# Closing the last counted level of an expert queue behind six token tiles, and adding the second bias on VectorE from tile 7 on

### What does this kernel compute?

```
x = x + gnn(layernorm(x), edges)            # two gathered rows per node, 4 heads of 64 channels
logits = xn @ gate_w + gate_b               # xn = layernorm(x)
top2_vals, top2_idx = top_k(softmax(logits), 2)
per expert e: h = gelu(xn @ W1[e] + b1[e]); y = h @ W2[e] + b2[e]
x = x + sum over the node's two experts of top2_val * y
```

### What was edited?

`PART = 6` closes level 4 after 34 token tiles (28 of groups 0 to 3 and six of group 4) in place of 35, with a second count on TensorE for those six tiles. `READY` ends with 61 in place of 63, and `complete(k)` is 75 for token tiles 0 to 33 in place of 77 for 0 to 34 (token tile 34 keeps 77). The last level's small arithmetic covers three counts (24 columns) before and four (32 columns) after. `EARLY_BIAS` goes from 50 to 7.

```diff
-EARLY_BIAS = 50
+PART = 6
+EARLY_BIAS = 7
...
-    READY = [2 * START[g + 1] - (E - 1) for g in FULL]
     FROM = FULL[-1]
-    CEILS = GROUPS - FROM
+    PARTED = START[FROM] + PART
+    COUNTED = [START[g + 1] for g in FULL[:-1]] + [PARTED]
+    READY = [2 * k - (E - 1) for k in COUNTED]
+    CEILS = GROUPS - FROM + 1
...
+    def row(g):
+        return g if g <= FROM else g + 1
...
     def complete(k):
-        return min(TILES, 2 * START[max(FROM, GROUP[k]) + 1] + E - 1)
+        return min(TILES, 2 * (PARTED if k < PARTED else START[GROUP[k] + 1]) + E - 1)
...
         count_bank = bank[7][:, GT * E:GT * E + E]
+        part_bank = bank[7][:, GT * E + E:GT * E + 2 * E]
...
-                    until = START[FULL[lev] + 1] if lev < NF else NT
-                    for k in range(START[FULL[lev - 1] + 1] if lev else 0, until):
+                    for k in range(COUNTED[lev - 1] if lev else 0, COUNTED[lev] if lev < NF else NT):
                         sp.wait_ge(s_scat[SLOT[k]], 32 * use(k))
...
-                                        filled[:, g, :].unsqueeze(1).to_broadcast([P, m, E]), ALU.add))
-                t.did(dve.tensor_tensor(filled[:, g + 1, :], count_bank, filled[:, g, :], ALU.add))
+                                        filled[:, row(g), :].unsqueeze(1).to_broadcast([P, m, E]), ALU.add))
+                if g == FROM:
+                    t.did(dve.tensor_tensor(filled[:, FROM + 1, :], part_bank, filled[:, g, :], ALU.add))
+                t.did(dve.tensor_tensor(filled[:, row(g + 1), :], count_bank, filled[:, row(g), :], ALU.add))
...
+                if g == FROM:
+                    for i in range(PART):
+                        pe.matmul(part_bank, ones[:, :], both16[:, i, :], start=i == 0, stop=i == PART - 1)
                 for i in range(n_g):
                     ins = pe.matmul(count_bank, ones[:, :], both16[:, i, :], start=i == 0, stop=i == n_g - 1)
```

More of the change, by code:

```diff
@@ L115, in gnn_moe @@
     assert DUMMIES <= GT and WIDTH == HC * D and CAP % P == 0 and P == 2 * DH and KC == 2 and H == 4 and E == 8
-    READY = [2 * START[g + 1] - (E - 1) for g in FULL]
     FROM = FULL[-1]
-    CEILS = GROUPS - FROM
+    PARTED = START[FROM] + PART
+    COUNTED = [START[g + 1] for g in FULL[:-1]] + [PARTED]
+    READY = [2 * k - (E - 1) for k in COUNTED]
+    CEILS = GROUPS - FROM + 1
+    assert FULL == tuple(range(FROM + 1)) and 0 < PART < SIZES[FROM]
+    def row(g):
+        return g if g <= FROM else g + 1
     NF = len(FULL)
@@ L225, in gnn_moe @@
         posi = sb("posi", [P, NT, TOP], I32)
-        filled = sb("filled", [P, GROUPS + 1, E])
+        filled = sb("filled", [P, GROUPS + 2, E])
         filled_i = sb("filled_i", [1, E], I32)
@@ L331, in gnn_moe @@
         count_bank = bank[7][:, GT * E:GT * E + E]
+        part_bank = bank[7][:, GT * E + E:GT * E + 2 * E]
         oh_bank = bank[7][:, 512 - P:512]
         square_bank = bank[7][:, P - 32:P - 32 + D]
-        assert GT * E + E <= P - 32
+        assert GT * E + 2 * E <= P - 32
         def seven_rows(dram, g):
@@ L961, in last_tiles @@
                 A = slice(0, CEILS * E)
-                t.did(dve.tensor_scalar(tdown[:, A], filled[:, FROM + 1:GROUPS + 1, :].rearrange("p l e -> p (l e)"),
+                t.did(dve.tensor_scalar(tdown[:, A], filled[:, FROM + 1:GROUPS + 2, :].rearrange("p l e -> p (l e)"),
                                         1.0 / P, (P / 2 - 0.5) / P, ALU.mult, ALU.add))
@@ L1141, in back @@
                 if g == LAST:
-                    dve.tensor_copy(filled_i[:, :], filled[0:1, GROUPS, :]).then_inc(s_fill, 1)
+                    dve.tensor_copy(filled_i[:, :], filled[0:1, GROUPS + 1, :]).then_inc(s_fill, 1)
                     t.wait()
```

### Where does the old version spend its time?

How to read it: one execution, slowest core, us unless ns; L and a number is a source line. 1 busy time by engine, 2 the same in 40 slices (tenths; PEclk the granted TensorE clock), 3 DMA queues, 4 the chain that set the end, 5 groups by cost and what they waited for, 6 DMA issues and landing times.

```text
span 630.4 us, 13185 instructions
## 1 busy us (share of the span) xinstructions
PE 485.6 (77%) x3084; PEld 422.0 (67%) x3084; DVE 362.8 (58%) x1186; ACT 304.6 (48%) x680; POOL 311.6 (49%) x352
## 2 busy tenths in 40 slices
PE   5696899388220899989989999999999999993000
PEld 4564666268120688978979989899999999993000
DVE  1687559025682485784686757553444477775332
ACT  2473885245332666756658666644444444440000
POOL 6500008477247777476475621600000677777773
PEclk9797999879665799997999999999999999998555
DMA  7929697673416547456366452532224589988762
GB/s 259 356 84 299 203 281 217 213 241 89 147 50 213 154 159 246 131 179 205 118 198 195 147 177 89 195 122 69 85 68 127 150 254 281 272 262 271 207 199 86
DMA packets 84886, 114.97 MB, mean 182 GB/s; under 512 B 12940, under 2 KB 72788, under 8 KB 84688
## 3 DMA queue, kind: packets, MB, share of 16 engines
q1 hardware_dynamic: 49136, 54.98, 28.0%
q0 software_dynamic: 13440, 34.36, 18.4%
q10 hardware_dynamic: 22240, 24.80, 11.6%
HBM read 64.70 MB, written 49.47 MB: 181 GB/s over the span
## 4 chain that ended last, share of the span: by engine, by line
PE 53%; issue 12%; DVE 11%; POOL 9%; DMA 5%; ACT 5%; ACTq 2%; SPq 1%; POOLq 0%; DVEq 0%
PE bank L1418 6%; PE bank L1450 6%; PE bank L1443 6%; PE bank L1419 6%; PE bank L1442 6%; PE bank L1422 6%; PE bank L1431 6%; PE bank L1330 5%; PE bank L1292 4%; POOL dispatched_rows L605 4%; POOL gx L619 3%; DMA xr<-x,edge 2%; DVE gx L1043 2%; DMA xin<-dispatched_rows 1%; DVE gx L1064 1%
## 5 line engine op out<-in xcount | busy, mean ns | idle before, releaser
L619 POOL DMA_INDIRECT gx<-expert_rows,posi x98 | 100.5, 1026 | 112.3 <-DMA expert_rows<-yb 90.0
L605 POOL DMA_INDIRECT dispatched_rows<-gx,posi x98 | 103.9, 1060 | 92.6 <-DVE posi L1137 36.3
L1228 DVE TENSOR_TENSOR xTlo<-bank,xThi 128x256 fp32r<-128x256 f32 x105 | 44.4, 423 | 129.9 <-ACT xThi L749 128.1
L1442 PE MATMUL bank<-w2hi,hThi 128*128 x420 | 106.2, 285 | 0.2 <-ACT yb L764 0.2
L1443 PE MATMUL bank<-w2lo,hThi 128*128 x420 | 105.5, 284 | 0.0
L1418 PE MATMUL bank<-w1hi,xThi 128*128 x210 | 95.0, 452 | 2.2 <-issue 1.3
L758 ACT ACTIVATE hb<-bank 128x512 f32<-128x512 f32 x105 | 62.9, 599 | 57.3 <-PE bank L1422 56.3
L749 ACT ACTIVATE xThi<-bank 128x256 fp32r<-128x256 f32 x105 | 40.3, 384 | 102.8 <-PE bank L1292 102.0
L1419 PE MATMUL bank<-w1lo,xThi 128*128 x210 | 85.4, 406 | 0.0
L1442 PEld LDWEIGHTS bank<-w2hi,hThi 128*128 128x128 f32 x420 | 80.6, 192 | 4.9 <-issue 0.6
L1443 PEld LDWEIGHTS bank<-w2lo,hThi 128*128 128x128 f32 x420 | 80.6, 192 | 4.5
(11 more groups left out here) (206 smaller groups left out, 782.7 us busy)
## 6 DMA issues: line engine op xcount, KB each, us to landing
xin<-dispatched_rows SPq DMA_DIRECT2D x105, 128.0 KB
expert_rows<-yb ACTq DMA_DIRECT2D x105, 128.0 KB
xa<-x SPq DMA_DIRECT2D x7, 896.0 KB, 7.5
gnn_rows<-gx ACTq DMA_DIRECT2D x7, 896.0 KB, 5.1
xr<-gnn_rows SPq DMA_DIRECT2D x49, 128.0 KB, 3.3
out<-xr SPq DMA_DIRECT2D x49, 128.0 KB, 3.2
xr<-x ACTq DMA_DIRECT2D x5, 896.0 KB, 7.2
transformed_rows<-xt SPq DMA_DIRECT2D x7, 604.0 KB, 5.2
```

The lines of the kernel that those rows point to most:

```text
L605: pool.indirect_dma_start(xs, bass.IndirectOffsetOnAxis(posi[:, k, i:i + 1], 0), gx[:, SLOT[k], 0:D], None, bounds_check=XS_ROWS - 1, oob_ ...
L619: pool.indirect_dma_start(gx[:, c + i * GT, 0:D].bitcast(I32), None, ys, bass.IndirectOffsetOnAxis(posi[:, k, i:i + 1], 0), bounds_check=X ...
L1442: pe.matmul(o, lhs, weights(w2hi, at, c * D, D), start=c == 0, stop=False)
```

### How fast was the old version?

| what | us |
|---|---|
| median of the runs | 631.19 |
| the profiled execution, its own time | 632.16 |
| span of the profiled execution | 630.4 |
| TensorE busy | 485.6 (77%) |
| VectorE busy | 362.8 (58%) |
| ScalarE busy | 304.6 (48%) |
| GpSimd busy | 311.6 (49%) |
| combining gathers, first and last start | 490.9 and 620.0 |

### What was expected?

The prediction took TensorE's per-tile loop to bound the kernel from about 200 to 573 us, with GpSimd's combining gathers setting the end. Its terms, -6.9 + 1 - 4.7 + 6 = -4.6 us, gave 626.5 us, range 619 to 633.5.

### Faster or slower?

New time over old: 1.0116, so slower.

The kernel takes 639.35 us, the median of 4 runs (638.69 to 640.33), against 631.11 us of the kernel before beside it: a ratio of 1.0116, 95% interval 1.0091 to 1.014. It is slower by 8.2 us. The span of the profiled execution is 637.9 us.

The account below looks back on a forecast made before the run.

Parts of the forecast that it names:

- The end set by combining, two tiles earlier, 6.9 us off: At the kernel's end, GpSimd's combining gathers start after 75 stored tiles in place of 77, taking 6.9 us off.
- One microsecond of new waiting at the last level: The last level moves from tile 63 to 61, its scatters and padding stores stay: 1 us waiting for its first load.
- At most 4.7 us from 43 matmuls less: On TensorE, tiles 7 to 49 each lose a bias matmul of 0.11 us: 4.7 us at most comes off.
- About 6 us lost on VectorE, 0.8 us x 2 slots x 4 groups: Additions lengthen slots at each group's message arithmetic, where VectorE has no gap; TensorE waits for low halves: about 6 us lost.
- Fills nearly all that is left: In mid-kernel VectorE is busy 28.58 of 40 us; eleven additions at 0.84 us fill nearly all the rest.
- The strongest way to the other side: VectorE becomes the limit in all five groups, three slots each: 12.6 us, about 633 us; chance of slower 0.19.

### Why was the prediction wrong?

The kernel was forecast at 626.5 us (its sum gives 626.6), with 619 to 633.5 as the range and 0.64 for faster. It took 639.35 us against 631.11, slower by 1.16%. The main cause is the address that VectorE reads for each of 43 more tiles before it can add that tile's bias row. With the bias moved to tile 7 and nothing else the kernel took 642.42 us against 631.47; with the same additions, but a fixed row and so no read for those tiles, 632.51 us. The reads, on top of the additions, are worth 9.9 of the 10.95 us. The granted clock is not behind this: from tile 12 to tile 53 TensorE took 173.1 us in the changed kernel and 163.2 us with the fixed row, 9.9 us less, at a granted clock of 0.98 both times, and the level alone leaves this stretch as it was (161.2 us against 162.1). (With the bias alone it was 0.96, and two slots are 1.5 us longer together than in the changed kernel.)

**The end set by combining, two tiles earlier, 6.9 us off.** This held. With the level alone changed the kernel took 626.79 us against 631.47, 4.7 us less, and its tiles ran 2.6 us late behind a new wait at the last level; 6.9 less 2.6 is 4.3. The gathers ran from 484.9 to 613.4 us in place of 490.9 to 620.0, about as long and earlier. In the changed kernel a later loop hides the same gain: its last tiles are 16.7 us late, and the kernel ends 8.2 us late.

**One microsecond of new waiting at the last level.** The wait came, and the size was too small: 2.6 us with the level alone, 3.9 us in the changed kernel. TensorE waited 1.79 and 1.76 us for the first load. The slot behind the one with the wait was stretched as well, to 3.99 us with the level alone and 5.44 us in the changed kernel, where 3.48 us is usual; in the changed kernel the granted clock fell to 0.50 in that slot, and its matmuls started 0.21 us apart in place of 0.12; with the level alone the clock stayed at 1.00.

**At most 4.7 us from 43 matmuls less.** With only those matmuls left out the kernel took 628.05 us against 631.47, 3.4 us less (2.5 to 5.6). The bound was not passed: 26 of the 46 slots of tiles 7 to 52, counted from TensorE's first transposes of one tile to those of the next, became 0.08 to 0.14 us shorter. In the others no such gain shows, so TensorE set the pace in little more than half of them.

**About 6 us lost on VectorE, 0.8 us x 2 slots x 4 groups.** This is the step that failed. The kernel with the bias on VectorE took 642.42 us, the one with neither the matmuls nor the additions 628.05 us: the cost is 14.4 us, over twice the estimate, 9.9 us of it for the reads and 4.5 us for the additions (632.51 - 628.05). The price of a slot was right; the count of slots was wrong. In the changed kernel 16 of the 46 slots are longer by 0.3 us or more than in the one with neither, by 12.4 us together, 0.8 us each. The prediction took only two slots of each group's message arithmetic to be full. Thirteen of the 16 lie in the same four stretches, three or four in each: beside the message arithmetic also where the short arithmetic ahead of it and that of the queue's levels stand. The other three lie in the routing of a group's nodes.

In such slots the instructions ahead of the read are often short and cover little of it: behind one of 0.19 us VectorE stood idle 0.72 us in the changed kernel, behind one of 0.77 us 0.04 to 0.57 us, and behind 1.28 us of work not at all. "Fills nearly all that is left" in a window of 40 us was the warning: a mean of the window was taken for room in each slot.

**The strongest way to the other side** was this mechanism in 15 slots, 12.6 us, and 633 us. It had the cause and was short by 6 us: by 1.8 in the cost on VectorE, by 2.9 in the wait at the last level, and by 1.3 in the gain from the matmuls. With the measured sizes the prediction's sum is -6.9 + 3.9 - 3.4 + 14.4 = 8.0 us, against 8.2 measured.

The idle time ahead of the additions follows the loss through three kernels: above that of the kernel before it is 20.1 us with the bias alone (+1.69%), 6.6 us with the addition put behind the subtraction that makes hTlo, the low half of the second product's input (+0.68%), and 0.8 us without the reads (+0.12%). Of the idle time ahead of the 43 additions with the bias alone, 20.5 us, only 0.3 us lie ahead of the start of the read. The reads alone, put into the kernel before with no addition, cost 3.7 us. That is less than the 9.9 us they cost beside the additions. That without the additions VectorE has idle time that takes part of them up would fit, but no run shows it; and there the step that takes the read address into the addition, 0.05 us on the issuing side, is missing too.

The Trainium skill, Perfetto Trace Analysis, section Sequencer Loop, says that a sequencer pushes engine instructions into a queue and starts control instructions itself, in its microcode. The trace agrees: the read appears on VectorE's issuing side, with 0.50 us at one place, while the addition waits to be issued, and in the kernel with reads alone the idle time ahead of the hTlo subtraction behind them grows from 20.3 to 30.0 us. The Trainium skill, DMA: Bandwidth & Descriptors, section Latency and other measured facts, gives about 600 ns as the floor of a `tensor_load`, and TENSOR_LOAD is what the trace calls this read. Here its median on VectorE is 0.31 us, so the measurement decides; what matters is that with the register instructions behind it the addition starts 0.71 to 1.65 us after the read.

Left open: the 4.6 us that remain when the addition stands behind the hTlo subtraction, and why the whole change (+8.2 us) is 2.0 us above the sum of its two parts (-4.7 and +10.95). The larger loss at the last level, 3.9 in place of 2.6 us, would be 1.3 us of that, but the intervals of these runs are wider than the difference.

### What carries over to other kernels?

An instruction that takes its address from a register cost its engine the read as well, and the read was hidden only by work that was already running or queued ahead of it: look at the gap that the profile shows ahead of such instructions, and count it slot by slot, at the engine that sets the pace, where the queue is full. Work moved from the busiest engine to one with idle time paid only in slots where that idle time lies. And two changes in one are best priced apart: here a gain of 4.7 us was covered by a loss of 10.95 us.

### What did the runs show of the hardware?

A register read that nothing uses held up the instruction behind it: 43 such reads made the kernel 3.7 us slower. In the changed kernel the same read of one word took a median of 0.31 us on VectorE, and up to 1.24 us; the addition that uses it started 0.71 us after it at the soonest.

After TensorE had stood idle 1.76 us for the load at the last level, the window of 20 us around the wait shows a granted clock of 0.91, with 1.00 on either side: TensorE worked on at the higher of its two levels (2.4 GHz) and from 428 to 430 us, about 2 us after the wait, stood at the lower (0.50, 1.2 GHz). With the level alone the wait was 1.79 us, the windows from 404 to 420 and from 420 to 436 us both show 1.00, and the slot after the wait lasted 3.99 us in place of 5.44. The runs do not show what made the difference.
